# Attention with an FFT mixer: first key copies on two queues, an earlier turn of the first unit's maxima, later bulk loads

## What was changed

The copies of the second head's first keys go from ACT's queue to SP's. The row of unit 0 is turned and copied before the first-pass tiles of unit 1, and SP sends it directly behind the loads of x for batches 1 and 2. The loads of `wos`, `fb`, `bob` and of x for batch 3 move behind the row of unit 1.

```diff
@@ sp_first
             for dst, src in ((q1[A, 0], hiT[A, 0]), ...):
                 sp.dma_start(dst, src).then_inc(q_in, 16)
+            sp.wait_ge(high0_done, 2)
+            for dst, src in ((k1[A, 1], hiT[Bh, 1]), (k1[Bh, 1], hiT[Bh, 1])):
+                sp.dma_start(dst, src).then_inc(k_in, 16)
             sp.wait_ge(low0_done, 2)
...
             sp_toep(sp, 1)
-            for b, landed in ((1, x1_in), (2, x2_in), (3, x3_in)):
+            for b, landed in ((1, x1_in), (2, x2_in)):
                 sp.dma_start(ys[:, of(b), :], xv[:, of(b), :]).then_inc(landed, 16)
-            sp.dma_start(wos[:, :, :], ...)
-            sp.dma_start(fb[:, :], ...)
-            sp.dma_start(bob[:, :], ...)
+            sp.wait_ge(aux_free, AUX['m', 0] + 1)
+            sp.dma_start(q2[0:1, 0, :], mrow[:, :]).then_inc(mrow_in, 16)
             sp.wait_ge(far_pool, 5)
             sp.wait_ge(far_act, 11)
             for i in range(4):
                 sp.dma_start(far_d..., far_parts[i]).then_inc(far_out, 16)
+        def sp_later(sp):            # wos, fb, bob, and ys for batch 3
...
@@ act_first
-            for dst, src in ((k1[A, 0], hiT[A, 1]), (k1[Bh, 0], hiT[A, 1]), (k1[A, 1], hiT[Bh, 1]), (k1[Bh, 1], hiT[Bh, 1])):
+            for dst, src in ((k1[A, 0], hiT[A, 1]), (k1[Bh, 0], hiT[A, 1])):
                 act.dma_start(dst, src).then_inc(k_in, 16)
@@ SP's turns
-                    else:
+                    elif index > 0:
                         sp_mrow(sp, index)
+                        if index == 1:
+                            sp_later(sp)
@@ PE's turns
                     if what == '1':
+                        if index == NT:
+                            pe_max(pe, 0)
                         pe_pass1(pe, index)
...
                     elif what == 'm':
-                        pe_max(pe, index)
+                        if index > 0:
+                            pe_max(pe, index)
@@ DVE's turns
                     if what == 'R':
+                        if index == NT:
+                            dve_max(dve, 0)
                         dve_rowmax(dve, index)
...
-                        dve_max(dve, index)
+                        if index > 0:
+                            dve_max(dve, index)
```

More of the change, by code:

```diff
@@ L296, in sp_first @@
             sp_toep(sp, 1)
-            for b, landed in ((1, x1_in), (2, x2_in), (3, x3_in)):
+            for b, landed in ((1, x1_in), (2, x2_in)):
                 sp.dma_start(ys[:, of(b), :], xv[:, of(b), :]).then_inc(landed, 16)
-            sp.dma_start(wos[:, :, :], wo.rearrange("(a p) n -> p a n", p=128)).then_inc(wos_in, 16)
-            sp.dma_start(fb[:, :], fbias.rearrange("(a n) -> a n", a=1).to_broadcast([128, D])).then_inc(fb_in, 16)
-            sp.dma_start(bob[:, :], bo.rearrange("(a n) -> a n", a=1).to_broadcast([128, D])).then_inc(fb_in, 16)
+            sp.wait_ge(aux_free, AUX['m', 0] + 1)
+            sp.dma_start(q2[0:1, 0, :], mrow[:, :]).then_inc(mrow_in, 16)
             sp.wait_ge(far_pool, 5)
@@ L306, in sp_first @@
             sp.wait_ge(zeroed, 12)
+        def sp_later(sp):
+            sp.dma_start(wos[:, :, :], wo.rearrange("(a p) n -> p a n", p=128)).then_inc(wos_in, 16)
+            sp.dma_start(fb[:, :], fbias.rearrange("(a n) -> a n", a=1).to_broadcast([128, D])).then_inc(fb_in, 16)
+            sp.dma_start(bob[:, :], bo.rearrange("(a n) -> a n", a=1).to_broadcast([128, D])).then_inc(fb_in, 16)
+            sp.dma_start(ys[:, of(3), :], xv[:, of(3), :]).then_inc(x3_in, 16)
         def sp_far(sp, n):
```

## What the kernel has to compute

```python
dots = einsum('bhid,bhjd->bhij', q, k) * scale + rel_bias      # q, k, v: projections of layernorm(x)
attn = softmax(dots, axis=-1)
out  = einsum('bhij,bhjd->bhid', attn, v) -> (b, n, h*d) @ Wo + bo
x = x + layernorm(out)
x = x + layernorm(real(ifft(fft(layernorm(x)) @ w)) + bias)
```

## Baseline

| what | value |
|---|---|
| time, median of 3 runs | 1306.86 us (1306.7 to 1306.88) |
| the profiled execution, own time | 1305.8 us |
| its span | 1304.0 us |
| busy: PE, DVE, ACT, POOL | 96%, 88%, 91%, 88% |
| chain that ended last | PE 79%, ACT 9%, issue 4%, DVE 3%, POOL 2%, SPq 2% |

### One profiled run, no edit

How to read it: one execution, slowest core, us unless ns; L and a number is a source line. 1 busy time by engine, 2 the same in 40 slices (tenths; PEclk the granted TensorE clock), 3 DMA queues, 4 the chain that set the end, 5 groups by cost and what they waited for, 6 DMA issues and landing times.

```text
span 1304.0 us, 42360 instructions
## 1 busy us (share of the span) xinstructions
PE 1256.6 (96%) x17494; PEld 809.8 (62%) x17494; DVE 1142.8 (88%) x2935; ACT 1188.2 (91%) x1473; POOL 1143.5 (88%) x686
## 2 busy tenths in 40 slices
PE   4699999999999999999999999999999999999996
PEld 2255666666666666666666666666666666666665
DVE  6888999989889889888889898988998998988865
ACT  5699999999999999988999999999899999998895
POOL 8399999988888999898899899998899899988893
PEclk9899999999999999999999999999999999999999
DMA  6732223332223333213333322333222343321301
GB/s 182 203 94 62 59 70 95 94 95 67 64 60 95 110 95 88 64 49 84 95 95 90 93 72 62 95 94 94 66 70 54 95 127 95 87 71 46 81 18 34
DMA packets 69793, 109.65 MB, mean 84 GB/s; under 512 B 11008, under 2 KB 33536, under 8 KB 69600
## 3 DMA queue, kind: packets, MB, share of 16 engines
q1 hardware_dynamic: 68960, 106.08, 30.3%
q10 hardware_dynamic: 640, 0.86, 0.3%
HBM read 53.06 MB, written 3.24 MB: 43 GB/s over the span
## 4 chain that ended last, share of the span: by engine, by line
PE 79%; ACT 9%; issue 4%; DVE 3%; POOL 2%; SPq 2%; DMA 1%; DVEq 0%; ACTq 0%
PE st L862 19%; PE pre L862 10%; PE pv L877 9%; PE pv L879 8%; PE pv L878 8%; PE aux L902 6%; PE st L844 6%; PE aux L932 4%; ACT P L963 4%; PE pre L844 3%; ACT PP L980 3%; PE aux L923 2%; POOL PP L1041 2%; PE aux L913 1%; ACT ys L1014 1%
## 5 line engine op out<-in xcount | busy, mean ns | idle before, releaser
L1041 POOL TENSOR_TENSOR PP<-P,PP 128x1024 f16<-128x1024 f32 x504 | 1061.3, 2138 | 126.2 <-ACT PP L980 123.6
L980 ACT ACTIVATE PP<-P 128x1024 f16<-128x1024 f32 x504 | 516.7, 1054 | 1.0
L1085 DVE CUSTOM_DVE_ANT_0 st<-st,toep 128x1024 f32<-128x1024 f32 x342 | 421.6, 1246 | 9.1 <-issue 7.4
L877 PEld LDWEIGHTS pv<-V,PP 128*128 128x128 f16 x4032 | 372.0, 99 | 87.6 <-issue 61.6
L877 PE MATMUL pv<-V,PP 128*128 128x65 f16 x4032 | 411.0, 193 | 1.4 <-POOL PP L1041 1.3
L878 PE MATMUL pv<-V,PP 128*128 128x64 f16 x4032 | 409.8, 193 | 0.0
L879 PE MATMUL pv<-V,PP 128*128 128x65 f16 x4032 | 408.7, 195 | 0.0
L878 PEld LDWEIGHTS pv<-V,PP 128*128 128x128 f16 x4032 | 373.7, 97 | 24.6
L879 PEld LDWEIGHTS pv<-V,PP 128*128 128x128 f16 x4032 | 374.0, 97 | 0.0
L963 ACT ACTIVATE P<-st 128x1024 f32<-128x1024 f32 x336 | 341.6, 1025 | 26.5 <-DVE st L1097 22.6
L862 PE MATMUL st<-q,k 128*128 128x512 f16 x1364 | 341.5, 380 | 4.9 <-ACT P L963 3.2
(11 more groups left out here) (188 smaller groups left out, 1379.7 us busy)
## 6 DMA issues: line engine op xcount, KB each, us to landing
toep<-brow_d SPq DMA_DIRECT2D x64, 480.0 KB, 4.6
q<-hiT SPq DMA_DIRECT2D x128, 128.0 KB, 2.4
k<-hiT SPq DMA_DIRECT2D x124, 128.0 KB, 2.3
near<-erow_d SPq DMA_DIRECT2D x64, 154.0 KB, 4.3
q<-loT SPq DMA_DIRECT2D x64, 128.0 KB, 2.4
k<-loT SPq DMA_DIRECT2D x64, 128.0 KB, 2.4
k<-far_d SPq DMA_DIRECT2D x62, 64.0 KB, 2.0
ys<-L_attn_x SPq DMA_DIRECT2D x7, 512.0 KB, 5.8
```

The lines of the kernel that those rows point to most:

```text
L877: nc.tensor.matmul(acc, PP[:, u % 2, j, 0, part], v[:, DH:2 * DH + 1], start=(j == 0), stop=False)
L980: nc.scalar.activation(PP[:, u % 2, j, 0, :], P32[:, a % RING, :], ACT.Copy).then_inc(ph_done, 1)
L1041: nc.gpsimd.tensor_tensor(PP[:, u % 2, j, 1, :], P32[:, a % RING, :], PP[:, u % 2, j, 0, :], ALU.subtract).then_inc(lo_done, 1)
L1085: nc.vector.tensor_tensor_reduce(out=banks[:, :], in0=banks[:, :], in1=toep[:, u % 3, 128 * tile:128 * tile + N], scale=1.0, scalar=-3.0e3 ...
```

## Expected

The prediction took the fill of the pipeline as the limit, not PE or arithmetic. DVE's 1.4 + 2.3 - 0.75 = 3.0 us, of which 2.75 reach the end, gave 1304.1 us, between 1303.2 and 1305.9.

## Timing with the edit

Change in run time: -0.24%.

The change made the kernel faster by 0.24%: 1304.14 us against 1307.23 us (medians of 11 runs each), ratio 0.9976 with a 95% interval of 0.9967 to 0.9986. The profiled execution took 1303.59 us, and its span is 1301.8 us.

What follows compares the result with a forecast made beforehand.

Steps and rivals of the forecast that it cites:

- The first keys: Preamble: with two key copies per queue ACT is free about 1.3 us earlier, so row maxima start about 1.4 us earlier.
- Why the row was late: Unit 0's row, issued at 42.58 behind bulk loads, would be issued near 38.0, ending PE's 1.33 us wait.
- What ends last then: Before the first second-pass tile: projection behind loT takes about 1.1 us, tile starts near 43.5 instead of 46.63: 3 us.
- the count of DVE's idle time: On DVE before the second pass: 1.4 + 2.3 us of idle time removed - 0.75 = 3.0 us gained.
- How much reaches the end: Behind the first second-pass tile PE is at 9 tenths in nearly every slice: 2.75 of 3 us reach the end.
- The way to a slower end: 1.6 MB of loads behind the second row disturb copies or column sums, costing 5 us: about 1309; slower by over 0.2%: 0.07.

## Afterwards

### Why the prediction was right in its sum, and where a step missed

The main cause: before, the row of maxima of unit 0 stood on SP's queue behind four stores of the far bias (256 KB each, issued from 39.50 to 42.48 us), which the bulk loads had held up in turn, and PE could not start the second pass before the row landed, at 46.63 us. With the row ahead of those stores, and the first keys copied from two queues, as the only two edits, the kernel took 1304.23 us, against 1305.94 for the kernel before beside it (ratio 0.9983); the whole change took 1304.14 us against 1307.23 (ratio 0.9976, its interval overlapping). The two work in series, and the keys pay only where the row is early: the row alone gave 1305.13 us against 1305.94 (by its interval not told from zero), the keys alone made it slower, 1308.38 against 1306.91 us, and the whole change without the keys took 1305.23 us.

*The first keys.* The prediction had the row maxima start 1.4 us earlier, since ACT is freed 1.3 us sooner and DVE behind it. Measured: 29.07 to 27.56 us, 1.5 us. That held, by two parts: DVE ended its preamble at 27.55 in place of 28.69 us, and the 0.33 us that the first maximum had waited for its scores are gone.

*Why the row was late.* The prediction put the row behind the bulk loads, and counted on the later loads and the early turn of the maxima to bring it forward. This step missed: it left out the stores, ahead of which the change also puts the row. The loads were issued by 39.38 us, before DVE copied the row at 40.87; behind that copy only the stores were still in the way. With the loads back ahead of the row the kernel took 1304.02 us, and with the turn back in its old place 1304.31 us: taken away one at a time, neither costs anything that can be told from zero. A row issued at 39.27 us, 1.3 us later than with the whole change, still comes in time. The sum stood nevertheless, because it was built on what ends last behind the row, and not on when the row is there. Loads moved alone, with the row still behind the stores, were not tried, and stay a rival way to the same gain. What the stores wait for was ready on ACT at 37.32 us, so by an estimate from the rows of before (stores 2.98 us long) they would be issued by 40.3 us, ahead of the copy at 40.87, and the row near 41.2 in place of 42.58. So the runs show that the loads need not be moved once the row is ahead of the stores; that moving them does nothing by itself they do not show.

*What ends last then.* The prediction named the projection behind DVE's loT: loT done near 42.4, the projection 1.1 us, the tile at 43.5. Measured: loT done at 42.59, the tile at 43.30, as the projection ran at 2.4 GHz and took 0.7 us. This held, and so did the count of DVE's idle time (two waits of 0.97 and 1.36 us ahead of loT and of the first near bias are gone). That this projection ends last is also why the early turn gains so little: DVE's gap for it (0.55 us until the copy and 0.37 us behind it) delays the same loT.

*How much reaches the end.* Of about 3 us the prediction let 2.75 through. Measured: 2.91 us at the second unit's row, 2.2 us in the spans of the two profiles, 3.09 us between the medians (1.8 to 4.3 us by the interval). That the forecast came within 0.1 us of the measured time is partly luck: the traces show less than 2.75 us, and the median of the kernel before moved from 1305.94 to 1307.23 us between groups of runs. The trace of before is of a run at a mean granted clock of 0.991, which only 19 of 54 runs of the kernel before reached, while 7 of 11 did with the whole change; that fits the larger difference of the medians. Where the lead of 2.91 shrinks (0.23 us by 890 us, 0.27 us more by the last stores) was not tested.

*What the prediction left out: TensorE's clock.* While PE waits for DVE's maxima it is granted 1.2 GHz, in all kernels here. When it is back at 2.4 GHz differs: before, and with the whole change, ahead of the second-pass tiles (1.04 and 1.03 us for the first), but with the keys alone only near 50 us (1.89 and 1.91 us for the first two). So the keys alone turned a tile start 0.33 us earlier (46.30 for 46.63) into a second row issued 1.35 us later (61.78 for 60.43). PE idled for 2.34 us ahead of those tiles, against 1.33 us before. With the row early the first tile ran at 1.2 GHz in four traces of five kernels other than the whole change (1.71 to 1.91 us), at 2.4 GHz only with the loads put back. The Trainium skill, "TensorE: Matmul & The Clock Gate", section "What's actually happening", says that one and the same kernel shows a different number of matmuls at the lower clock from run to run. No run here counts such matmuls twice for one kernel, as each has one trace; but the mean granted clock of whole runs of one kernel does differ, for the kernel before from 0.987 to 0.991. What the Trainium skill says there would fit the fact that the trace with the turn put back shows some 0.9 us lost to the clock at the first tile, while its median is only 0.17 us longer. How much of the early turn's worth is the clock stays open: 6 of 11 runs with the whole change had a mean of 0.992, and none of 11 with the turn put back.

*The way to a slower end.* Loads behind the second row were feared to collide or to hold up DVE's column sums. They are 1.2 MB (two loads of 512 KB and two of 64 KB), and not the 1.6 MB of the prediction. They are issued from 58.27 us on at 0.4 to 0.6 us each, land in 3.6 to 4.9 us, and the sums run at 75.2 us: no wait. With the loads back at their early place the kernel took 1304.02 us, so that their late place costs nothing that can be told from zero.

### What to carry to other kernels

For a small transfer that others wait for, read from the timeline what the queue issues between the moment its data is ready and its own issue: that is what stands directly in the way, and what was issued before it matters only if it held that up. Where a second limit follows the first, removing the first alone only lengthens the wait for the second, and can cost PE's clock as well. A part of a change that looks like its core can be worth nothing if something else ends last just behind it.

### What the runs showed of the hardware

SP's issue of a load can take longer when much is under way: for wos and fb 1.71 and 1.70 us behind the loads of x (at 35.46 and 37.21 us, before, where the DMA moved 299 GB/s from 36 to 40 us), 0.43 and 0.58 us for the same two at 58.27 and 58.74 us, after (40 GB/s from 58 to 60 us). It does not always: bob, of fb's size, took 0.43 us directly behind fb (at 38.95 us, before). A second-pass tile of four matmuls takes 1.03 us at 2.4 GHz and 1.89 us at 1.2 GHz, so that two tiles at the lower clock undid more than the 0.33 us that the keys alone had brought at PE.
